# Attention: SP begins all loads and stores of an image at its first step, behind a wait for mixing

## Chip, cores and metric

The kernel runs on one core of one Trainium2 chip. The metric is the device time of one execution in microseconds (us); the time before is 3401.68 us, the median of three runs (3399.16 to 3410.80).

## The reference, cut to what matters

64 images of 224 x 224 are cut into 14 x 14 patches and turned into tokens, 32 text tokens are joined, attention and a quantized feed-forward layer follow. The change is in the attention part:

```python
def attn(x, ...):                      # x: (64, 228, 192), 12 heads of 16
    q, k, v = split(x @ qkv_w.T + qkv_b)
    qgr, kgr = qr(q).Q, qr(k).Q        # orthonormal columns, per image and head
    dots = einsum('bhnd,bhmd->bhnm', qgr, kgr)
    attn_g = dots * dots * scale
    mixed = einsum('oc,bcnm->bonm', conv_w, concat([attn_g, attn_g], 1)) + conv_b
    out = einsum('bhnm,bhmd->bhnd', softmax(mixed), v)
    return out @ proj_w.T + proj_b
h = h + attn(layernorm(h), ...)        # this sum is written out for the next stage
```

## The kernel before

The stages run one after the other: tokens, a resampling pass, qkv, the factors of the QR (`factor`), attention (`attend`), feed-forward (`ffn`). q and k of an image, the inverse factors (`rinv`) and v lie in device memory between the stages.

`attend` walks over 64 images, numbered g = 2i + b. An image has six steps (q = 0 to 5), each for 40 queries. All engines run the same walk (`attention_walk`, L931) in queues of their own that meet at semaphores. `before(i, b, n)` and `after(i, b, n)` name the image n places earlier or later. In image g:

- **PE.** Each step does `mix` (L1205), which mixes the heads, then `turn` of the step before (transposes of the probabilities). `outputs` weighs, lays, scales back and projects images g-1 (parts 0 and 1, in steps 4 and 5) and g-2 (parts 2 to 5, in steps 0 to 3). `dots` (L1192) works ahead on g+1 (steps 0 and 1) and g+2 (steps 4 and 5), and `on` (L1177) at step 2 multiplies q and k of g+2 by their factors. `mix` of step 0 waits for all four groups of relays of its image.
- **DVE.** `lows` (row minima of the mixed scores, L1412), `copies`, and at step 4 `residual` of g-2 (L1435). `residual` needs h of its image loaded and the store before last out of the same `res` buffer.
- **ScalarE (ACT).** `exps`, and `squares` (L1332), which write the squared dots of group k to `by_head[k]`: groups 1 to 3 of g+1 at steps 0 to 2, group 0 of g+2 at step 5.
- **GpSimd (POOL).** First `relay` (L1143) for g+1: 24 DMAs, six for each group k, that lay `by_head` out by query in `by_query`. A relay waits for its squares and for all mixes up to image g-1, since these read the same buffer. Then `widen` of v for g (L1135), then `blocks` for g+3 (L1127), which needs `rinv` of g+3 to be loaded and `on` of g+2 to be done. Only then does its next image begin.
- **SP** issues all loads and stores. In image g: `store` of g-2, which waits for `res_done`, so for `residual` of g-2 at step 4 (L1084); then `load_h` of g (three transfers), `load_qk` of g+3 (q and k, then rinv in two), `load_v` of g+2 (two). These queue behind the store's wait.

Most tiles of an image have two buffers, chosen by b.

Of the kernel before, what the change touches and what calls it, by code (L numbers as in the profile page):

```python
# [25 lines left out]
B = 64  # L26
# [896 lines left out]
NQ = SLOTS // 2  # L923
# [7 lines left out]
def attention_walk(eng, image):  # L931

    image(0, 0)
    image(0, 1)
    image(1, 0)
    with eng.Fori(1, B // 2 - 2) as i:
        image(i, 1)
        image(i + 1, 0)
    image(B // 2 - 2, 1)
    image(B // 2 - 1, 0)  # L940
    image(B // 2 - 1, 1)


def before(i, b, n=1):
    for _ in range(n):
        i, b = (i, 0) if b else (i - 1, 1)
    return i, b


def after(i, b, n=1):  # L950
    for _ in range(n):
        i, b = (i + 1, 0) if b else (i, 1)
    return i, b


def exists(i, b):
    return not isinstance(i, int) or 0 <= 2 * i + b < B


def attend(nc, io, tokens, scratch):  # L960
# [5 lines left out]
    with ExitStack() as ctx:  # L966
# [6 lines left out]
        def sem(name):  # L973
            return ctx.enter_context(nc.semaphore("d_" + name))

        def two(make, name, *a):
# [41 lines left out]
        dots_done, squared, mixed, lows_done, exp_done, turned, turned_out = (sem(n) for n in (  # L1018
            "dots_done", "squared", "mixed", "lows_done", "exp_done", "turned", "turned_out"))
        weighed, raw_done, laid, inv_done, scaled, returned, o_t_done, projected, res_done = (sem(n) for n in (  # L1020
            "weighed", "raw_done", "laid", "inv_done", "scaled", "returned", "o_t_done", "projected", "res_done"))
        fence, pool_fence = sem("fence"), sem("pool_fence")
        block = ctx.enter_context(nc.Block())
        tiles = ((0, T0), (1, T1))
        CONSTS, ZEROED, SETUP, PADS = 16 * 21, 4, 14, 8
# [11 lines left out]
        def atleast0(value):  # L1037
            return max(value, 0) if isinstance(value, int) else value
# [9 lines left out]
        @block.sync  # L1048
        def _(sp):
            for tile, name in ((ident, "ident"), (out_w, "out_w"), (head_of, "head_of")):  # L1050
                sp.dma_start(tile[:], io[name]).then_inc(const_in, 16)
            sp.wait_ge(zeroed, ZEROED)
            for tile, name in ((mix_raw, "mix"), (mix_scale, "mix_scale"), (mix_here, "mix_here")):
                for s in range(2):
                    for f in range(2):
                        to, of = HALF_ROWS * s + SUB * HG * f, ROWS1 * f
                        sp.dma_start(tile[to:to + SUB * HG], io[name][of:of + SUB * HG]).then_inc(const_in, 16)
                    to = HALF_ROWS * s + USED
                    sp.dma_start(tile[to:to + 1], io[name][ONE_ROW:ONE_ROW + 1]).then_inc(const_in, 16)

            def load_qk(i, b):
                g = 2 * i + b
                sp.wait_ge(on_done, atleast0(g - 1))
                sp.dma_start(qk_t[b][:], scratch["qk_t"][g]).then_inc(qk_in[b], 16)
                sp.wait_ge(blocks_done, atleast0(g - 1))
                for t in range(2):
                    sp.dma_start(rinv[b][:, 2 * t:2 * t + 2, :], scratch["rinv"][t, g].rearrange("f c d -> c f d"))\
                      .then_inc(rinv_in[b], 16)

            def load_v(i, b):  # L1070
                g = 2 * i + b
                sp.wait_ge(v32_done, atleast0(g - 1))
                sp.dma_start(v[b][:, 0], scratch["v"][g, 0:T0]).then_inc(v_in[b], 16)
                sp.dma_start(v[b][0:T1, 1], scratch["v"][g, T0:N]).then_inc(v_in[b], 16)

            def load_h(i, b):
                g = 2 * i + b
                sp.dma_start(h[b][:, 0, :], img[g, 0:HALF_N]).then_inc(h_in[b], 16)
                sp.dma_start(h[b][0:NP - HALF_N, 1, :], img[g, HALF_N:NP]).then_inc(h_in[b], 16)
                sp.dma_start(h[b][NP - HALF_N:, 1, :], io["txt"][g]).then_inc(h_in[b], 16)  # L1080

            def store(i, b):
                g = 2 * i + b
                sp.wait_ge(res_done, g + 1)  # L1084
                for t in range(2):
                    sp.dma_start(h2[g, HALF_N * t:HALF_N * t + HALF_N], res[b][:, t, :]).then_inc(stored[b], 16)

            load_qk(0, 0)
            load_qk(0, 1)
            sp.wait_ge(setup, SETUP)  # L1090
            load_v(0, 0)
            load_v(0, 1)
            load_qk(1, 0)

            def image(i, b):
                if exists(*before(i, b, 2)):
                    store(*before(i, b, 2))
                load_h(i, b)
                if exists(*after(i, b, 3)):
                    load_qk(*after(i, b, 3))  # L1100
                if exists(*after(i, b, 2)):
                    load_v(*after(i, b, 2))

            attention_walk(sp, image)
            for b in range(2):
                store(B // 2 - 1, b)
            for b in range(2):
                sp.wait_ge(stored[b], 32 * B // 2)
# [723 lines left out]
def build(nc, io, out):  # L1832
    tokens = nc.dram_tensor("s_tokens", (PAIRS, 128, 2 * D), F32, kind="Internal").ap()
    scratch = scratch_tensors(nc)
    with nc.sbuf_tensor("far", [128, 2], F32) as far:
        used = tokenize(nc, io, tokens, far)
        resample(nc, io, tokens, far)
    clear_semaphores(nc, used)
    qkv(nc, io, tokens, scratch)
    factor(nc, scratch)  # L1840
    attend(nc, io, tokens, scratch)
    ffn(nc, io, scratch, out)
# [103 lines left out]
```

## Time and profile before

| | before |
|---|---|
| median of 3 runs | 3401.68 us |
| profiled execution: its own time | 3396.65 us |
| profiled execution: span | 3395.0 us |
| busy share of the span: PE, DVE, ACT, POOL | 80%, 68%, 57%, 29% |
| attention, first mix of image 0 to last work | about 1267 to 2897 us |
| mean granted clock of PE over the span | 0.857 of 2.4 GHz |

The profile is of one execution. Its times are microseconds from the start of the span. Each group of rows below is named where it is read.

### The profile page before, as it was taken

How to read it: one execution, taken by the hardware profiler on the slowest of the kernel's cores; microseconds unless marked ns; L12 is line 12 of the kernel's file. 1: busy time of each engine (PE TensorE's matmuls, PEld its weight loads, DVE VectorE, ACT ScalarE, POOL GpSimd, SP SyncE). 2: the span in 40 equal slices, each digit the busy share in tenths (PEclk: the TensorE clock that was granted, in tenths of full speed). 3: DMA queues.
4: the chain of work that ended last, by engine and by line, in shares of the span. 5: the costliest groups of instructions: out<-in, count | busy, mean ns of one | idle time of the engine just before them, and what ended most of it. 6: DMA issues, size and time to landing. Idle time of an engine off the chain costs nothing. (4 is left out here: it accounts for less than half of the span.)

```text
span 3395.0 us, 83056 instructions
## 1 busy us (share of the span) xinstructions
PE 2714.6 (80%) x28296; PEld 1580.9 (47%) x28296; DVE 2310.4 (68%) x4462; ACT 1919.6 (57%) x3844; POOL 987.1 (29%) x1739
## 2 busy tenths in 40 slices
PE   7888887499991029989889898898989888577776
PEld 3434433377770015545545455455545454345454
DVE  7999999444546936656656566565666556688888
ACT  5666666133330016666766666666766665477776
POOL 0000000000000045556555555565565653000000
PEclk9888889699995557888988888888999889788988
DMA  2222221144444034545555555555555553122222
GB/s 67 64 66 66 65 64 61 53 132 133 130 131 57 0 92 123 146 130 145 143 138 142 139 139 145 138 146 131 140 149 139 146 132 90 53 76 70 76 70 70
DMA packets 338595, 356.24 MB, mean 105 GB/s; under 512 B 187211, under 2 KB 270252, under 8 KB 338414
## 3 DMA queue, kind: packets, MB, share of 16 engines
q0 software_dynamic: 125920, 180.22, 19.9%
q1 hardware_dynamic: 172446, 164.13, 17.3%
q10 hardware_dynamic: 40176, 11.21, 1.5%
q8 instruction: 30, 0.49, 0.1%
q14 instruction: 23, 0.19, 0.0%
HBM read 114.51 MB, written 71.96 MB: 55 GB/s over the span
## 5 line engine op out<-in xcount | busy, mean ns | idle before, releaser
L1152 POOL DMA_DIRECT2D d_by_query<-d_by_head x1536 | 884.9, 585 | 113.7 <-issue 55.8
L1412 DVE TENSOR_REDUCE d_low<-d_mix_ps 128x2 f32<-128x456 f32 x768 | 449.9, 628 | 644.5 <-PE d_mix_ps L1215 644.5
L1344 ACT ACTIVATE d_prob<-d_mix_ps,d_low 128x228 f32<-128x228 f32 x1536 | 567.0, 452 | 418.4 <-DVE d_low L1412 418.3
L1215 PE MATMUL d_mix_ps<-d_by_query,d_mix_w 64*64 64x456 f32 x3072 | 437.1, 641 | 171.1 <-DMA d_by_query<-d_by_head 124.1
L1422 DVE COPY d_prob_t<-d_turn_ps 128x480 f32<-128x480 f32 x768 | 465.4, 648 | 0.8 <-PE d_turn_ps L1229 0.8
L1336 ACT ACTIVATE d_by_head<-d_dots_ps 120x1368 f32<-120x1368 f32 x256 | 335.9, 1312 | 108.4 <-PE d_dots_ps L1200 104.0
L1229 PEld LDWEIGHTS d_turn_ps<-d_ident,d_prob 60*128 60x128 f32 x6144 | 244.3, 152 | 323.9 <-issue 323.9
L1622 PE MATMUL e_hid_ps<-e_part,e_w1q 96*128 96x384 bf16 x1368 | 286.1, 356 | 86.1 <-DVE e_part L1775 86.1
L1200 PE MATMUL d_dots_ps<-d_k_on,d_q_on 16*120 16x228 f32 x3072 | 303.4, 417 | 9.0 <-issue 5.8
L1229 PE MATMUL d_turn_ps<-d_ident,d_prob 60*128 60x60 f32 x6144 | 298.7, 244 | 0.9 <-DVE d_prob_t L1422 0.9
L1187 PE MATMUL d_dots_ps<-d_qk_t,d_rinv_wide 32*32 32x228 f32 x3072 | 90.9, 403 | 211.9 <-DVE d_mix_w L1405 210.2
L1200 PEld LDWEIGHTS d_dots_ps<-d_k_on,d_q_on 16*120 16x120 f32 x3072 | 194.2, 199 | 93.1 <-issue 88.2
L1215 PEld LDWEIGHTS d_mix_ps<-d_by_query,d_mix_w 64*64 64x64 f32 x3072 | 93.1, 143 | 305.4 <-issue 305.4
L205 PE MATMUL a_off_ps<-a_conv_w,a_patch_t 128*128 128x512 f32 x392 | 234.9, 729 | 0.0
L1622 PEld LDWEIGHTS e_hid_ps<-e_part,e_w1q 96*128 96x128 bf16 x1368 | 139.1, 105 | 184.3 <-issue 94.4
L1689 ACT ACTIVATE e_act<-e_hid_ps,e_b,e_w_scale 128x384 f32<-128x384 f32 x228 | 152.1, 667 | 71.7 <-PE e_hid_ps L1622 66.4
L1131 POOL TENSOR_TENSOR d_rinv_wide<-d_rinv,d_odd_of 96x128 f32<-96x128 f32 x64 | 25.0, 391 | 571.9 <-DMA d_rinv<-s_rinv 545.4
L1246 PE MATMUL d_out_ps<-d_prob_t,d_v 128*32 128x240 f32 (+1 forms) x3072 | 185.3, 374 | 1.4 <-DVE d_res L1440 0.7
L659 PE MATMUL b_qk_ps<-b_w,b_normed_t 97*128 97x384 f32 (+3 forms) x512 | 180.2, 494 | 0.6 <-ACT b_normed_t L707 0.6
L424 POOL MEMSET r_ones<- 1x128 f32 x1 | 0.2, 194 | 618.0 <-POOLq L112 618.0
L1187 PEld LDWEIGHTS d_dots_ps<-d_qk_t,d_rinv_wide 32*32 32x32 f32 x3072 | 47.9, 112 | 237.3 <-issue 227.2
L1595 POOL DMA_DIRECT2D out<-e_res x38 | 20.9, 550 | 459.1 <-DVE e_res L1797 459.1
(168 smaller groups left out, 4354.8 us busy)
## 6 DMA issues: line engine op xcount, KB each, us to landing
d_by_query<-d_by_head POOLq DMA_DIRECT2D x1536, 106.9 KB, 3.6
s_qk_t<-b_qk_t SPq DMA_DIRECT2D x64, 342.0 KB, 3.0
d_qk_t<-s_qk_t SPq DMA_DIRECT2D x64, 342.0 KB, 5.9
a_window<-windows SPq DMA_DIRECT2D x49, 306.0 KB, 2.8
a_patch_t<-patches_t SPq DMA_DIRECT2D x49, 256.0 KB, 2.9
s_h<-d_res SPq DMA_DIRECT2D x128, 85.5 KB
e_h<-s_h SPq DMA_DIRECT2D x38, 288.0 KB, 3.6
e_h_again<-s_h SPq DMA_DIRECT2D x38, 288.0 KB, 2.9
```

The lines of the kernel that those rows point to most:

```text
L205: last = nc.tensor.matmul(out[:, 0:hi - lo], patch_t[b][:, c, u, :], conv_w[:, c, lo:hi], start=False, stop=c == 1)
L659: last = nc.tensor.matmul(qk_ps[t][0:rows, 0:2 * D], normed_t[b][0:C + 1 - c, c, T0 * t:T0 * t + rows], w[0:C + 1 - c, c, 0:2 * D], start= ...
L1152: pool.dma_start(by_query[b][to:to + HG * (SUB - 1) + 1:HG], by_head[k][SLOTS * SUB * s:SLOTS * SUB * (s + 1), slot, :]).then_inc(relayed[ ...
L1200: last = nc.tensor.matmul(dots_ps[0:ROWS_P, slot, N * t:N * t + N], q_on[b][rows, bank, HALF_N * t:HALF_N * t + ROWS_P], k_on[b][rows, ban ...
L1215: last = nc.tensor.matmul(mix_ps[s][to:to + HALF_ROWS, 0:2 * N], mix_w[rows:rows + HALF_ROWS, :], by_query[b][rows:rows + HALF_ROWS, 2 * q ...
L1229: last = nc.tensor.transpose(view(turn_ps[u][:, 4 * SUB * H * t + 2 * SUB * c + SUB * s:], [4 * SUB, H], [1, SUB]), prob[q % 2][s][rows, c ...
L1246: last = nc.tensor.matmul(natural(out_ps[rows:rows + QUAD, NPAD * (r - lo):]), v32[b][0:keys, t, x, :], prob_t[b][0:keys, t, x, :], start= ...
L1336: nc.scalar.activation(by_head[k][:], dots_ps[0:ROWS_P, :, 0:2 * N], ACT.Square).then_inc(squared, 1)
L1344: last = nc.scalar.activation(prob[q % 2][s][:, c, 0:N], mix_ps[s][:, N * c:N * c + N], ACT.Exp, scale=-1.0, bias=low[q % 2][:, s, c:c + 1])
L1412: nc.vector.tensor_reduce(low[q % 2][:, s, :], mix_ps[s][:, 0:2 * N].rearrange("p (c n) -> p c n", c=2), AX_X, ALU.min).then_inc(lows_done, 1)
L1422: nc.vector.tensor_copy(prob_t[b][:, :, :, at:at + 4 * SUB], view(turn_ps[u][:], [4 * SUB * H, 2], [4 * SUB, H], [1, 4 * SUB]))\
L1622: last = nc.tensor.matmul(hid_ps[f % 3][:, 0:T], w1q[:, c, 128 * f:128 * f + 128], part[b][:, r, c, :], start=(r, c) == (0, 0), stop=(r, c ...
```

## The change

`SP`'s part of one image is put in another order. It begins with a wait until all mixes of the images before g are done (`mixed` at 6g), and one increment of a semaphore nobody waits for (`sp_fence`). Then it issues `load_qk` of g+3 (as before), `load_v` of g+1 (before: g+2), `store` of g-3 (before: g-2) and `load_h` of g-1 (before: g). The prologue no longer loads v of image 1; the end stores image 61 and loads h of image 63 after the walk. Nothing changes on the other engines.

```diff
-        fence, pool_fence = sem("fence"), sem("pool_fence")
+        fence, pool_fence, sp_fence = sem("fence"), sem("pool_fence"), sem("sp_fence")
...
             load_v(0, 0)
-            load_v(0, 1)
             load_qk(1, 0)
 
             def image(i, b):
-                if exists(*before(i, b, 2)):
-                    store(*before(i, b, 2))
-                load_h(i, b)
+                sp.wait_ge(mixed, NQ * (2 * i + b))
+                sp.sem_inc(sp_fence)
                 if exists(*after(i, b, 3)):
                     load_qk(*after(i, b, 3))
-                if exists(*after(i, b, 2)):
-                    load_v(*after(i, b, 2))
+                if exists(*after(i, b)):
+                    load_v(*after(i, b))
+                if exists(*before(i, b, 3)):
+                    store(*before(i, b, 3))
+                if exists(*before(i, b)):
+                    load_h(*before(i, b))
 
             attention_walk(sp, image)
+            store(B // 2 - 2, 1)
+            load_h(B // 2 - 1, 1)
             for b in range(2):
                 store(B // 2 - 1, b)
```

## Rows read from the trace of the kernel before

**Rows 1.** Windows of three stages: busy time (instructions) by engine, granted clock, DMA share, GB/s.

```profile
640.00:1040.00 400.00, 381.71 (x4864) 282.87 (x4864) 185.70 (x704) 144.05 (x257) 5.99 (x4) 0.97 0.46 125
1267.13:1321.88 54.75, 49.72 (x512) 24.54 (x513) 26.47 (x46) 31.64 (x62) 27.70 (x50) 0.59 0.40 110
1321.88:2848.40 1526.52, 1366.37 (x18597) 773.91 (x18595) 936.22 (x1769) 1008.18 (x2011) 896.34 (x1583) 0.89 0.54 141
```

**Rows 2.** Windows of single images, first mix to the next image's first mix.

```profile
1321.88:1343.27 21.39, 20.44 (x309) 11.81 (x307) 15.26 (x29) 16.38 (x34) 12.97 (x23) 1.00 0.62 162
2225.86:2247.02 21.16, 20.40 (x310) 11.80 (x307) 15.34 (x29) 16.49 (x33) 14.61 (x26) 1.00 0.61 161
2429.74:2450.90 21.16, 20.40 (x310) 11.80 (x307) 15.34 (x29) 16.50 (x33) 14.72 (x26) 1.00 0.60 159
2273.94:2300.92 26.98, 26.75 (x307) 14.65 (x307) 15.38 (x29) 15.44 (x32) 14.72 (x26) 0.73 0.48 131
2350.47:2379.46 28.99, 28.99 (x307) 15.69 (x307) 15.39 (x29) 15.44 (x32) 14.72 (x26) 0.65 0.44 122
```

**Rows 3.** Timeline of PE, its mixes from the last of one image on.

```profile
2243.53 1.00 PE L1215 MATMUL d_mix_ps<-d_by_query,d_mix_w 64*64 64x456 f32 x8
2247.02 0.99 PE L1215 MATMUL d_mix_ps<-d_by_query,d_mix_w 64*64 64x456 f32 x8
2250.37 1.00 PE L1215 MATMUL d_mix_ps<-d_by_query,d_mix_w 64*64 64x456 f32 x8 [0.28 <-ACT d_prob L1344]
...
2260.39 1.00 PE L1215 MATMUL d_mix_ps<-d_by_query,d_mix_w 64*64 64x456 f32 x8 [0.21 <-ACT d_prob L1344]
2264.69 0.99 PE L1215 MATMUL d_mix_ps<-d_by_query,d_mix_w 64*64 64x456 f32 x8
2273.94 1.80 PE L1215 MATMUL d_mix_ps<-d_by_query,d_mix_w 64*64 64x456 f32 x8 [5.70 <-DMA d_by_query<-d_by_head]
2279.34 1.80 PE L1215 MATMUL d_mix_ps<-d_by_query,d_mix_w 64*64 64x456 f32 x8
```

**Rows 4.** Waits from 1321.88 to 2848.40: us in total, times, longest.

```profile
POOL d_rinv_wide L1131 <- DMA d_rinv<-s_rinv: 545.4, 59, 12.9
...
PE d_mix_ps L1215 <- DMA d_by_query<-d_by_head: 122.2, 33, 8.6
```

**Rows 5.** Timeline, lines of SP's queue and of POOL around the same images.

```profile
2249.77 0.39 POOL L1131 TENSOR_TENSOR d_rinv_wide<-d_rinv,d_odd_of 96x128 f32<-96x128 f32 x1 [8.90 <-DMA d_rinv<-s_rinv]
2250.84 10.38 POOL L1152 DMA_DIRECT2D d_by_query<-d_by_head  x18 [0.68 <-issue]
...
2261.14 0.79 SPq L1086 DMA_DIRECT2D s_h<-d_res  x2
2262.53 3.45 POOL L1152 DMA_DIRECT2D d_by_query<-d_by_head  x6 [1.32 <-issue]
2265.53 2.13 SPq L1067 DMA_DIRECT2D d_rinv<-s_rinv  x2
2265.97 0.52 POOL L1140 COPY d_v<-d_v 128x384 f32<-128x384 f32 x1
2268.55 0.38 SPq L1074 DMA_DIRECT2D d_v<-s_v  x1
```

**Rows 6.** Timeline of ACT, squares of groups 0 and 3 for one image.

```profile
2243.74 1.31 ACT L1336 ACTIVATE d_by_head<-d_dots_ps 120x1368 f32<-120x1368 f32 x1 [0.47 <-PE d_dots_ps L1200]
...
2253.50 1.31 ACT L1336 ACTIVATE d_by_head<-d_dots_ps 120x1368 f32<-120x1368 f32 x1
```

**Rows 7.** DMA from 1321.88 to 2848.40: volume; landing of relays (L1152), of rinv (L1067).

```profile
DMA packets 193475, 215.29 MB, mean 141 GB/s; under 512 B 117039, under 2 KB 158519, under 8 KB 193458
...
DMA to landing us min/median/max: 2.3/3.6/10.5
...
DMA to landing us min/median/max: 2.5/3.9/8.8
```

**Rows 8.** Waits of SP's queue, the same stretch.

```profile
SPq L1086 <- DVE d_res L1440: 1105.2, 61, 28.0
```

**Rows 9.** Lines of POOL, the same stretch: busy us, mean ns of one, idle before.

```profile
L1152 POOL DMA_DIRECT2D d_by_query<-d_by_head x1462 | 841.9, 584 | 79.0 <-issue 55.8 <-PE d_mix_ps L1215 15.0 <-ACT d_by_head L1336 8.0
```

## Prediction

> **What bounds the kernel now.** I read the stages first. Attention is the long one: from image 2 to the start of image 63 it lasts 1526.52 us for 61 images, 25.0 us each, and no engine is full: the granted clock of TensorE is 0.89 and the DMA engines are 54% busy [rows 1]. Then I laid single images side by side. Seven of the 61 take 21.5 us or less, with the clock at 1.00 (2.4 GHz) in each of those shown; others take 27 to 29 us, at 0.65 to 0.73, so mostly at 1.2 GHz [rows 2]. The work is the same in both: DVE is busy 15.3 to 15.4 us in each. The reader is to see that images differ by waiting and by clock, not by work.
>
> The chain of a clean image is mix (PE), lows (DVE), exps (ACT), then the next mix: 3.34 us a step, 4.30 us where weighing lies between two mixes, and 3.49 us from the last mix to the next image's first [rows 3]. Four steps of 3.34 with one of 4.30 and one of 3.49 make 21.15 us, the floor.
>
> The waits say what breaks it. PE's `mix` stood 122.2 us, in 33 pieces, until `d_by_query` had landed, the relays that GpSimd issues [rows 4]. After such a wait the steps take 5.40 us in place of 3.35 until the clock is back [rows 3]. GpSimd in turn stood 545.4 us in 59 pieces, 9.2 us in each image, until `d_rinv` had landed, ahead of `blocks` [rows 4]. That load is issued by SP only behind the store of image g-2, which waits for `residual` at step 4 of image g, and behind three loads of h and one of qk. So the order of SP's queue holds GpSimd's queue, and that holds the relays.
>
> One image shows it with times [rows 3, 5, 6]. The last mix of an image starts at 2243.53 and ends near 2244.5; from then the relays of the image after next might go. But GpSimd sits until 2249.77 for d_rinv, starts relaying at 2250.84 and ends at 2265.97. PE wants the data 3.49 us after the last mix at 2264.69, at 2268.2, and gets it at 2273.94: 5.7 us late, 8.0 us after the last relay was issued. The 8.0 us has a second cause. The usual time from issue to landing of a relay is 3.6 us, the worst 10.5 [rows 7], and SP's burst of ten transfers (2261.14 to 2268.9) lies exactly on the last relays. By the usual 3.6 us they would have landed at 2269.6.
>
> **The change part by part.** *Gate.* SP's wait on `mixed` at 6g and the fence add two instructions on a queue which is idle: it stood 1105.2 us for `residual` [rows 8]. I cost them at nothing. Behind the gate on SP are all its transfers; who waits for them comes next.
>
> *The wait for the residual in front of the loads* is gone. `store` is now of image g-3, whose residual was made in image g-1, so that wait is over on arrival. The same holds for `load_qk` (its `on` ran in image g-1) and for `load_v` of g+1 (its `widen` stands on GpSimd ahead of the relays of this image). So SP issues all ten transfers at once behind the gate.
>
> *Loads.* qk and rinv for g+3 come first behind the gate. In the example rinv of the image that begins at 2247.02 moves from 2265.53 [rows 5] to about 2245, some 20 us earlier. GpSimd reaches `blocks(g+3)` only after its 24 relays, some 17 us behind the gate, and rinv lands in 2.5 to 8.8 us [rows 7]. So the 9.2 us on GpSimd fall to nothing. h and v go the other way, about 4 us later than now, from step 4 of one image to the head of the next. v for g+1 is needed about 37 us later; h for g-1 is loaded in image g and used at step 4 of g+1; the store of g-3 must be over by the same point. Each has more than 15 us against a burst that now takes 8 to 10 us. The prologue loads v of image 1 later, behind qk of image 3, and it too is used only after relays. The tail adds one store and one load of h behind it (issue 0.3 to 0.8 us a line [rows 5]), in front of residuals that come over 10 us later. I cost both at nothing; if a cover failed, it would be one landing, up to 8 us once.
>
> *Relays.* They now start when square 0 is out: 2243.74 + 1.31 = 2245.05 [rows 6], plus the 0.7 us that GpSimd takes before a first relay, 2245.7. 24 issues of 0.584 us [rows 9] are 14.0 us, and one pause of 1.3 us as now; the squares 1 to 3 are ready before their turn (the last at 2254.81, its turn is about 2257). The last is issued at 2261.0 and lands 3.6 us later at 2264.6. PE wants it at 2268.2. Slack 3.6 us, where there was a lateness of 5.7. GpSimd's round, 14.0 + 1.3 + 0.7 + 0.5 + 0.4 = 17 us, is below 21.2 us, so it doesn't become the bound.
>
> *The collision moves.* The burst now lies on relays 0 and 1. From both sides: below, their landing is free, since nothing waits for a relay until the last. Above, all relays are pushed back and the last lands 10.5 us after its issue, at 2271.5, 3.3 us late. I take the value near the bottom: one image moves 215.29/61 = 3.53 MB, and 141 GB/s at a share of 0.54 means some 261 GB/s for full engines, so 13.5 us of traffic [rows 1, 7]. That fits into the 16.5 us from 2244.5 to the last issue, though burst and relays start together.
>
> *The sum.* 61 images at 21.2 us are 1293 us against 1526.5: 233 us less. Of this, 122 us are the waits [rows 4]; the other 111 us are steps at 1.2 GHz. They should go with the waits: images with no wait hold 1.00, and the stage from 640 to 1040 us, where PE is busy for 381.7 of 400 us, holds 0.97 [rows 1, 2]. If they didn't, 122 us would be left of the gain. I take 233 less 3 for leftovers. The Trainium skill (TensorE: Matmul & The Clock Gate, HAM oscillation) describes this pairing, DMA waits that make each following stretch of matmuls start cold; by that rule the trace agrees with the larger sum. The profiled execution took 3396.65 us (span 3395.0), so 3167; the median of the runs stands 5 us above it, so **3171 us**.
>
> **The rivals.** *The tail is still late in some images.* For: 3.6 us of slack is no more than one relay's own latency, and landings vary from 2.3 to 10.5 us. Against: the large ones need a burst on the tail. If half of the 233 us stays: 3401.7 - 117 = 3285 us.
>
> *Nothing gained, because transfers are what counts.* The bytes and their engines are unchanged; if an image took what its transfers take, moving them would move only the wait: 3400 us. Against: clean images run at 21.16 us with a DMA share of 0.60 to 0.61, the engines far from full [rows 2]. The Trainium skill (DMA: Bandwidth & Descriptors, Issuing engines are not separate DMA queues) says that transfers issued from SP and GpSimd share the same 16 engines and interleave; by that rule alone the burst costs as much as before wherever it stands.
>
> *Slower: the heads carry the delay to the tail.* If every last relay took 10.5 us, each image would wait 3.3 us and then run three steps cold, at about 2.0 us each: 9 us an image, against 3.8 now, so 61 x 5.2 = 317 us more, 3719 us. It decides from some 10 us of landing, where the wait is long enough to bring the clock down. Against: no burst is near the tail any more.
>
> *Slower: the clock stays low although no wait is left.* Images 0 and 1 run at 0.59 for 54.75 us with PE busy for 49.7 of it [rows 1]. At 29 us an image, as the coldest now [rows 2], it would be 243 us more, 3645 us. Against: image 2, the first with output work on PE, ran at 1.00 from its first mix on [rows 2].
>
> **How the numbers follow.** Chances: the forecast 0.80, late tails 0.11, nothing 0.05, heads delay tails 0.03, clock stays low 0.01. Under about 0.3% (10 us) a measurement can't tell a change of this kernel from none. Faster: the first two, 0.91; same 0.05; slower 0.04. The floor is 21.15 us x 61 and perhaps ten microseconds in the first images: 3155. Upward the range takes in the forecast with a wait of 0.5 us per image (3200) and the better half of the late tails: 3265.
>
> **What would show it.** Right: in the profile after, GpSimd no longer waits for d_rinv; relays start 2 to 3 us after the last mix of an image; SP's burst starts at 1 us after it; PE's wait for d_by_query is below 20 us; the granted clock in attention is 0.98 or more; an image takes 21.2 us. Wrong if PE still waits for d_by_query behind relays that were issued by 17.5 us after the last mix (contention carried over), if GpSimd waits for something new ahead of its relays, or if images without waits run cold.

## The result, and the profile after

| | before | after |
|---|---|---|
| median | 3401.03 us (4 runs) | 3228.97 us (4 runs, 3216.66 to 3233.22) |
| ratio | | 0.9483, 95% interval 0.9450 to 0.9516 |
| profiled execution | 3396.65 us | 3225.75 us (span 3224.1) |
| image 2 to image 63 | 1526.5 us | 1365.0 us |
| an image of these, mean | 25.0 us | 22.4 us |

The change takes 172 us away. The forecast was 3171 us, a gain of 231; the time lies inside the range of 3155 to 3265, 58 us above the forecast. The sign and the main cause were right; a quarter of the expected gain is missing, and most of the experiments look for that quarter. That the time still lies in the range owes something to how the range was drawn: its upper end was set to take in a part of the late tails, a rival with a chance of 0.11, and it is late tails that came.

The windows of the kernel after (us, busy time and instructions by engine in the order PE, PEld, DVE, ACT, POOL, granted clock, DMA share, GB/s): all images from 2 to 63, a clean one, then one that ends in a wait and its successor. They answer to [rows 1, 2].

```profile
1317.20:2682.22 1365.02, 1281.74 (x18598) 736.58 (x18595) 936.38 (x1769) 1004.00 (x2011) 894.49 (x1583) 0.96 0.76 158
2307.72:2328.86 21.14, 20.39 (x310) 11.80 (x307) 15.35 (x29) 16.48 (x33) 14.65 (x27) 1.00 0.78 169
2256.20:2280.63 24.43, 20.47 (x310) 11.84 (x307) 15.35 (x29) 17.79 (x34) 17.95 (x33) 0.96 0.88 164
2280.63:2307.72 27.09, 26.87 (x307) 14.71 (x307) 15.38 (x29) 15.42 (x32) 11.44 (x21) 0.72 0.44 112
```

The reader is to see two things. The clean image is at the floor of 21.15 us that the prediction worked out. And the DMA share rose from 0.54 to 0.76 for the same bytes. A part of this is only that the stretch is shorter; but 0.54 of 1526.5 us are 824 us and 0.76 of 1365.0 are 1037 us, so each packet also took longer.

The waits of the kernel after over the same stretch (us in total, times, longest), to be held against [rows 4]:

```profile
POOL d_by_query L1156 <- ACT d_by_head L1340: 395.6, 67, 9.2
...
POOL d_by_query L1156 <- issue: 39.0, 30, 3.5
PE d_mix_ps L1219 <- DMA d_by_query<-d_by_head: 38.7, 25, 3.6
POOL d_by_query L1156 <- PE d_mix_ps L1219: 30.2, 10, 5.5
```

GpSimd's 545.4 us for `d_rinv` are gone. It now waits for the squares of group 0, that is, it is early. PE's wait for the relays fell from 122.2 to 38.7 us, but not to nothing. Of the 75 us by which 61 images exceed 61 x 21.15, 39 are this wait, and the rest are steps at the lower clock behind some of the waits.

The timeline of one image after, the queues of SP and POOL and PE's mixes (start, duration), answers to [rows 3, 5]:

```profile
2252.71 1.00 PE L1219 MATMUL d_mix_ps<-d_by_query,d_mix_w 64*64 64x456 f32 x8
2253.99 0.32 SPq L1064 DMA_DIRECT2D d_qk_t<-s_qk_t  x1
2255.00 10.37 POOL L1156 DMA_DIRECT2D d_by_query<-d_by_head  x18 [7.02 <-ACT d_by_head L1340]
2258.52 3.48 SPq L1080 DMA_DIRECT2D d_h<-txt  x1
2266.69 3.45 POOL L1156 DMA_DIRECT2D d_by_query<-d_by_head  x6 [1.32 <-issue]
2270.61 0.40 POOL L1135 TENSOR_TENSOR d_rinv_wide<-d_rinv,d_odd_of 96x128 f32<-96x128 f32 x1
...
2273.86 0.99 PE L1219 MATMUL d_mix_ps<-d_by_query,d_mix_w 64*64 64x456 f32 x8
2280.63 1.80 PE L1219 MATMUL d_mix_ps<-d_by_query,d_mix_w 64*64 64x456 f32 x8 [3.21 <-DMA d_by_query<-d_by_head]
```

SP's burst begins 1.3 us and the relays 2.3 us after the last mix of an image, as forecast. The relays are all issued by 2270.14. PE wants them at 2277.35 (3.49 us after the last mix) and gets them at 2280.6: 10.5 us after the last issue, though SP's last issue lay 8 us before that. In the example before it was 8.0 us. No issue of SP is near the tail, but its transfers are: the load of h, issued by 2262.0, counts up its semaphore until 2272.7, after the last relay was issued. The landing line of the relays after, for [rows 7] with 2.3/3.6/10.5, shows it over all images:

```profile
DMA to landing us min/median/max: 2.3/6.2/13.6
```

### The profile page after: what moved, and what is told of

Its sections match the earlier page's. It is cut to its first block and busy times, and to the rows that moved or that the text cites. A ratio compares the mean times of both kernels' runs of the same rounds, so it can differ in the third digit from the quotient of the medians.

```text
span 3224.1 us, 83207 instructions
## 1 busy us (share of the span) xinstructions
PE 2617.1 (81%) x28296; PEld 1536.8 (48%) x28296; DVE 2310.5 (72%) x4462; ACT 1913.8 (59%) x3844; POOL 985.2 (31%) x1739
## 5 line engine op out<-in xcount | busy, mean ns | idle before, releaser
L1219 PE MATMUL d_mix_ps<-d_by_query,d_mix_w 64*64 64x456 f32 x3072 | 399.2, 588 | 99.0 <-ACT d_prob L1348 57.5
L1233 PEld LDWEIGHTS d_turn_ps<-d_ident,d_prob 60*128 60x128 f32 x6144 | 228.0, 142 | 290.5 <-issue 290.5
L1204 PE MATMUL d_dots_ps<-d_k_on,d_q_on 16*120 16x228 f32 x3072 | 282.1, 393 | 9.0 <-issue 5.8
L1233 PE MATMUL d_turn_ps<-d_ident,d_prob 60*128 60x60 f32 x6144 | 280.4, 233 | 0.9 <-DVE d_prob_t L1426 0.9
L1204 PEld LDWEIGHTS d_dots_ps<-d_k_on,d_q_on 16*120 16x120 f32 x3072 | 182.4, 187 | 86.7 <-issue 84.4
L205 PE MATMUL a_mod_ps<-a_conv_w,a_patch_t 128*128 128x352 f32 x392 | 154.8, 521 | 0.0
## 6 DMA issues: line engine op xcount, KB each, us to landing
d_by_query<-d_by_head POOLq DMA_DIRECT2D x1536, 106.9 KB, 6.2
```

What stands on the lines that cost most here:

```text
L205: last = nc.tensor.matmul(out[:, 0:hi - lo], patch_t[b][:, c, u, :], conv_w[:, c, lo:hi], start=False, stop=c == 1)
L1204: last = nc.tensor.matmul(dots_ps[0:ROWS_P, slot, N * t:N * t + N], q_on[b][rows, bank, HALF_N * t:HALF_N * t + ROWS_P], k_on[b][rows, ban ...
L1219: last = nc.tensor.matmul(mix_ps[s][to:to + HALF_ROWS, 0:2 * N], mix_w[rows:rows + HALF_ROWS, :], by_query[b][rows:rows + HALF_ROWS, 2 * q ...
L1233: last = nc.tensor.transpose(view(turn_ps[u][:, 4 * SUB * H * t + 2 * SUB * c + SUB * s:], [4 * SUB, H], [1, SUB]), prob[q % 2][s][rows, c ...
```

## The experiments

Times are medians of four runs or more, ratios are to the kernel before on the same chip. The experiments ran on four chips, and the kernel before took 3385 us there with e1 to e4, 3398 with e5 to e8, 3395 with e9, e10 and e12, 3394 with e11, against 3401 beside the kernel after. A difference in us to after is therefore uncertain by some 15 us; it counts where the ratios differ by more than their intervals, too. The following table has medians over images 3 to 62 in us, counted from the start of the last mix that the relays of an image must wait for (2252.71 above): first relay issued, last relay issued, last relay landed. They are worked out from the start and the landing of each relay in the trace. In an image without waits PE wants the relays at 24.6. PE's wait for them is in us, summed from image 2 to image 63.

| kernel | first relay | last issue | last landing | PE waits for relays | time | ratio (95%) |
|---|---|---|---|---|---|---|
| before | 8.3 | 21.9 | 28.7 | 122.2 | 3401 | |
| after | 2.3 | 16.6 | 24.9 | 38.7 | 3229 | 0.948 (0.945 to 0.952) |
| e1 rinv only | 2.3 | 15.6 | 20.3 | none | 3160 | 0.934 (0.930 to 0.938) |
| e2 hold kept | 12.3 | 25.6 | 30.3 | 139.4 | 3463 | 1.022 (1.017 to 1.027) |
| e3 no gate | 2.3 | 15.6 | 22.5 | none | 3154 | 0.932 (0.928 to 0.936) |
| e4 gate on relays | 2.3 | 16.3 | 24.9 | 25.4 | 3222 | 0.952 (0.948 to 0.956) |
| e5 less qk | 2.3 | 15.8 | 24.8 | 28.8 | 3217 | 0.947 (0.943 to 0.950) |
| e6 gate two steps on | 2.3 | 16.6 | 24.2 | 19.0 | 3207 | 0.943 (0.940 to 0.947) |
| e7 more qk | 2.3 | 16.8 | 25.2 | 51.3 | 3270 | 0.962 (0.958 to 0.967) |
| e8 few small packets | 2.3 | 16.6 | 24.5 | 30.7 | 3227 | 0.952 (0.947 to 0.957) |
| e9 rows in sixteens | 2.3 | 15.6 | 21.6 | 0.3 | 3153 | 0.929 (0.925 to 0.932) |
| e10 only qk at head | 2.3 | 15.6 | 20.3 | none | 3159 | 0.930 (0.927 to 0.933) |
| e12 qk not at head | 2.3 | 15.6 | 23.9 | 11.5 | 3186 | 0.939 (0.936 to 0.942) |
| e11 before in sixteens | 7.1 | 21.1 | 26.3 | 63.6 | 3300 | 0.973 (0.969 to 0.977) |

### Which part of the change made the gain

**e1.** Of before, only the order of the calls in `image` is changed:

```diff
             def image(i, b):
+                if exists(*after(i, b, 3)):
+                    load_qk(*after(i, b, 3))
                 if exists(*before(i, b, 2)):
                     store(*before(i, b, 2))
                 load_h(i, b)
-                if exists(*after(i, b, 3)):
-                    load_qk(*after(i, b, 3))
```

> The order of before, but with the load of q, k and rinv in front of the store, so that rinv comes an image earlier; all ten transfers stay one burst at step 4, on the tail of the relays. Only GpSimd's wait for rinv is gone. Theory W (that wait was the cost): GpSimd waits no more for d_rinv, relays start 2.3 us after the last mix, and most of the gain is there, 3170 to 3240 us. Rival C (the burst on the tail was the cost): relays still land 8 us after the last issue, less than half of the 172 us, 3320 us or more.

Measured 3160 us, 69 us better than the whole change (49 us by the ratios, whose intervals lie apart). GpSimd's wait for d_rinv is gone and nothing else of the change is in it. Windows and landing line of e1:

```profile
1316.95:2607.57 1290.62, 1241.47 (x18598) 718.11 (x18595) 936.29 (x1769) 1003.41 (x2011) 893.90 (x1582) 1.00 0.62 167
...
DMA to landing us min/median/max: 2.4/3.6/7.2
```

61 images take 1290.6 us, 21.16 each, at full clock. The timeline of e1 shows why the burst does no harm there though it stayed at step 4:

```profile
2110.56 3.45 POOL L1152 DMA_DIRECT2D d_by_query<-d_by_head  x6 [1.33 <-issue]
2114.01 0.52 POOL L1140 COPY d_v<-d_v 128x384 f32<-128x384 f32 x1
2114.15 0.81 SPq L1086 DMA_DIRECT2D s_h<-d_res  x2
```

With relays that start in time, the last one is issued at 2114.01 and the burst begins at 2114.15. The collision on the tail, which the prediction named as a second cause, came about only through the first: late relays ran into a burst that had its fixed place. While it lasts it has a price of its own, as e11 shows below.

**e2.** The other half: burst at the head, hold kept.

```diff
             load_v(0, 0)
-            load_qk(1, 0)
...
-                if exists(*after(i, b, 3)):
-                    load_qk(*after(i, b, 3))
                 if exists(*after(i, b)):
                     load_v(*after(i, b))
...
                     load_h(*before(i, b))
+                if exists(*after(i, b, 2)):
+                    load_qk(*after(i, b, 2))
```

> The kernel after, but q, k and rinv of g+2 are loaded in image g as the last of the burst at its head, in place of those of g+3 as the first. The burst is at the head, no transfer of SP is on the tail, yet GpSimd is held for rinv as before. Theory W: relays start 8 us or more after the last mix, and land too late; no more than a quarter of the gain, 3360 to 3450 us. Rival C: most of the gain, 3240 us or less.

Measured 3463 us, slower than before by 2.2%, a little above what was expected of theory W. Its waits:

```profile
POOL d_rinv_wide L1134 <- DMA d_rinv<-s_rinv: 632.4, 60, 15.4
```

The relays land 4.7 us after the last issue, undisturbed, and are still too late, because they begin at 12.3. So the gain of the change is the end of the wait for rinv, and rival C is out: with the tail clear nothing is gained while the hold stays. One reserve: the hold isn't only kept but longer than before (632 against 545 us), since rinv is last in the burst, so e2 doesn't tell what a clear tail would be worth with the hold as it was. e11 below speaks to that.

### Where the missing quarter went

**e3.** The kernel after without its gate:

```diff
             def image(i, b):
-                sp.wait_ge(mixed, NQ * (2 * i + b))
-                sp.sem_inc(sp_fence)
```

> The kernel after without SP's wait for mixing and the fence: q, k and rinv go as soon as their buffers are free (step 2 of the image before), the rest when GpSimd has widened v and the residual is made, near step 4. Theory T1 (what is left in the kernel after is the time in which the DMA engines drain burst and relays that were begun together, 3.53 MB at 160 to 180 GB/s): 0.5 of the 0.89 MB leaves the relays' window, PE waits less for d_by_query than the 38.7 us of after, 3170 to 3200 us. Rival T2 (the tail is late by the relays' own issue and by chance of landing, or whatever is near the tail): no better than after, 3225 us or more.

Measured 3154 us, better than T1 said; PE never waits for relays between images 2 and 63, and these take 1290.6 us in place of 1365.0. The gate, which the prediction had costed at nothing, costs all of this, 75 us between the medians (56 by the ratios). What it costs is the place that it gives to the transfers: q, k and rinv now go at 13.7, on the fourth group of relays, whose median landing rises from 3.9 us in e1 to 6.1; the last comes at 22.5, in time. The other seven go behind the relays' last issue, from 16.6 on.

**e4.** The gate put on the landing of this image's relays:

```diff
-                sp.wait_ge(mixed, NQ * (2 * i + b))
+                for k in range(GROUPS):
+                    sp.wait_ge(relayed[k], 16 * 2 * PER_GROUP * (2 * i + b + 1))
```

> The kernel after, with SP's gate moved ahead: it waits until the relays of its own image g have landed, some 5 us before the last mix of the image before, where the trace of after shows the DMA engines idle. T1: the burst drains before the next relays begin, landings of relays fall from 6.2 us to below 4.5, PE's wait for d_by_query is under 10 us, granted clock 0.99 in attention, 3160 to 3175 us. T2: landings and waits as in after, 3225 us.

T1's forecast failed: 3222 us, near the 3225 of T2. The timeline of e4:

```profile
2104.26 1.00 PE L1220 MATMUL d_mix_ps<-d_by_query,d_mix_w 64*64 64x456 f32 x8
2106.55 13.83 POOL L1157 DMA_DIRECT2D d_by_query<-d_by_head  x24 [5.02 <-ACT d_by_head L1341]
2106.83 0.32 SPq L1064 DMA_DIRECT2D d_qk_t<-s_qk_t  x1
```

The gate didn't open 5 us before the last mix; the burst began 2.6 us after it (median 3.2): relays that land at 24.9 open it late, the burst meets the next relays, and these land late again. This fits any account in which burst and first relays disturb each other; it doesn't tell them apart.

**e5, e7, e8, e6.** Doses of bytes and of packets, and the place. Each is the kernel after with one edit (the lines of e7 that make its tile and semaphore, and e8's branch for images 0 and 1, are left out):

```diff
 # e5
+                if isinstance(g, int) and g < 2:
+                    sp.dma_start(qk_t[b][:], scratch["qk_t"][g]).then_inc(qk_in[b], 16)
+                else:
+                    sp.dma_start(qk_t[b][:, 0:1], scratch["qk_t"][g][:, 0:1]).then_inc(qk_in[b], 16)
-                sp.dma_start(qk_t[b][:], scratch["qk_t"][g]).then_inc(qk_in[b], 16)
 # e7
                 sp.dma_start(qk_t[b][:], scratch["qk_t"][g]).then_inc(qk_in[b], 16)
+                sp.wait_ge(more_in[b], 16 * i)
+                sp.dma_start(more[b][:], scratch["qk_t"][g]).then_inc(more_in[b], 16)
 # e8, from image 2 on
-                    sp.dma_start(rinv[b][:, 2 * t:2 * t + 2, :], scratch["rinv"][t, g].rearrange("f c d -> c f d"))
+                    sp.dma_start(rinv[b][0:16, 2 * t:2 * t + 2, :],
+                                 scratch["rinv"][t, g].rearrange("f c d -> c f d")[0:16])
 # e6
-                sp.wait_ge(mixed, NQ * (2 * i + b))
+                sp.wait_ge(mixed, NQ * (2 * i + b) + 2)
```

> The kernel after, but from image 2 on only the first of the four pieces of q and k is loaded, 0.086 in place of 0.342 MB; the rest of the tile is left from images 0 and 1, so that part of the computation is left out. Theory T1 (drain): the last landing of an image's relays comes (0.256 MB at some 190 GB/s) 1.3 us earlier, 23.6 us after the last mix in place of 24.9, which gets below the 24.6 at which PE wants it: most of the 74 us of excess over 21.15 us an image goes, 3170 to 3190 us. T2 (chance of landing): 3210 us or more.

> The kernel after, with q and k of each image loaded a second time into a tile that nobody reads, 0.342 MB more in the burst. T1: last landing 1.8 us later at 26.7 us, PE waits 2 us in each image and the clock falls more often: 3330 to 3450 us. T2: 3225 to 3250 us.

> The kernel after, but from image 2 on only 16 of the 96 rows of rinv are loaded (the others are left from images 0 and 1, so that part of the computation is left out): 320 of the burst's 384 packets of 64 bytes gone, 0.02 MB. T1 in bytes: nothing, 3210 to 3235 us. Rival P (it is the number of packets that counts; the burst has about 1160): landing a quarter of 4.6 us earlier, 3170 to 3195 us.

> The kernel after, SP's gate two mixes later, so that the burst begins some 8 us after the last mix, on groups 1 and 2 of the relays. T1 (bytes in the window count, not their place in it): the last landing stays near 24.9 us, time within 20 us of after, 3200 to 3240. Rival H (the harm is that burst and first relays start together): 3160 to 3180. Rival N (the nearer the tail the worse): 3260 us or more.

e5 takes 0.256 MB out of each burst and the last landing stays at 24.8 us; 3217 us, 12 less than after, which is no clear difference. e7 puts 0.342 MB in and it moves by 0.3 us, to 25.2; 3270 us, far below the 3330 that T1 gave as the least, but 41 us above after. So bytes taken out of the burst gain nothing and bytes put in cost less than T1 said; T1, which divides bytes by one rate, falls. (A median near 24.6 can hardly move and the time still change: of 60 images the last relay lands later than 24.6 in 35 in after, 42 in e7, 34 in e5, 25 in e6, 19 in e12, 1 in e9.) e8 takes 320 packets of 64 bytes out: 24.5 us, 3227 us, no change within the noise, so neither is it the count of these packets. e6 moves the burst onto groups 1 and 2: 24.2 us and 3207 us, 22 us below after, though the intervals of the two ratios still overlap, and 53 above e3 (GpSimd waits 14.0 us for rinv in it). So the first relays are nothing special (rival H is out) and nearer the tail isn't worse (N is out).

**e10 and e12.** What is it in the burst, then? e10 gives e1 the gate in front of `load_qk`, so q, k and rinv are at the head and v, store and h at step 4. e12 has `load_qk` in front of the gate, so that of the burst only v, store and h are behind it. (The line that makes the semaphore is left out.)

```diff
 # e10, against e1
             def image(i, b):
+                sp.wait_ge(mixed, NQ * (2 * i + b))
+                sp.sem_inc(sp_fence)
                 if exists(*after(i, b, 3)):
                     load_qk(*after(i, b, 3))
 # e12, against after
-                sp.wait_ge(mixed, NQ * (2 * i + b))
-                sp.sem_inc(sp_fence)
                 if exists(*after(i, b, 3)):
                     load_qk(*after(i, b, 3))
+                sp.wait_ge(mixed, NQ * (2 * i + b))
+                sp.sem_inc(sp_fence)
```

> Gate and load of q, k and rinv at the head as in after; the store, h and v in the places of before (step 4, behind the residual). E: q, k and rinv have 96 rows and go over all engines, so they do no harm at the head: 3150 to 3175 us. Rival O (any overlap with the first relays harms): 3190 us or more.

> The kernel after with the gate behind load_qk: q, k and rinv go ahead as soon as their buffer is free, v, store and h stay behind the gate at the head. E: the transfers of 100, 114 and 82 rows are the harm and still meet the first relays: 3200 to 3240 us. Rival O': with 0.37 MB less at the head half of the loss goes, 3195 us or less.

e10 is at the floor (3159 us, last landing 20.3): 0.37 MB at the head does no harm. In e12, with the 0.51 MB of v, store and h at the head, the last landing is 23.9. Its time of 3186 us is 14 us better than theory E's best; 43 of the 75 us go, as rival O' said. e12 is no clean test, though. Its q, k and rinv go at 13.7, on the fourth group of relays, as in e3, where the last landing rose from 20.3 to 22.5 by it; and its v, store and h start 1.6 us earlier than in after. Largely free of the first is the median landing of the relays of groups 1 and 2: 5.2 and 5.5 us in e12, 6.4 and 7.0 in after, 3.6 and 3.9 in e10. So v, store and h at the head are enough to delay the relays, q, k and rinv alone are not, and how much these add when they come with the others stays open.

**e9.** The same bytes in the same order, cut otherwise (the lines that count the added increments are left out):

```diff
-                sp.dma_start(v[b][0:T1, 1], scratch["v"][g, T0:N]).then_inc(v_in[b], 16)
+                for lo, hi in ((0, 96), (96, T1)):
+                    sp.dma_start(v[b][lo:hi, 1], scratch["v"][g, T0 + lo:T0 + hi]).then_inc(v_in[b], 16)
...
-                sp.dma_start(h[b][:, 0, :], img[g, 0:HALF_N]).then_inc(h_in[b], 16)
-                sp.dma_start(h[b][0:NP - HALF_N, 1, :], img[g, HALF_N:NP]).then_inc(h_in[b], 16)
+                for lo, hi in ((0, 112), (112, HALF_N)):
+                    sp.dma_start(h[b][lo:hi, 0, :], img[g, lo:hi]).then_inc(h_in[b], 16)
+                for lo, hi in ((0, 80), (80, NP - HALF_N)):
+                    sp.dma_start(h[b][lo:hi, 1, :], img[g, HALF_N + lo:HALF_N + hi]).then_inc(h_in[b], 16)
...
                 for t in range(2):
-                    sp.dma_start(h2[g, HALF_N * t:HALF_N * t + HALF_N], res[b][:, t, :]).then_inc(stored[b], 16)
+                    for lo, hi in ((0, 112), (112, HALF_N)):
+                        sp.dma_start(h2[g, HALF_N * t + lo:HALF_N * t + hi], res[b][lo:hi, t, :]).then_inc(stored[b], 16)
```

> The kernel after, with the same bytes in the same order, but SP's transfers of 114, 82 and 100 rows are cut into 112 + 2, 80 + 2 and 96 + 4 rows (16 issues in the burst in place of 10). Theory E (a transfer of 114 rows runs on 6 DMA engines and one of 82 on 2, always the same ones, and there the relays queue): the burst is over sooner, landings of relays fall from 6.2 us to below 4.5, the last one at 22 us or earlier, PE's wait for d_by_query below 5 us: 3145 to 3175 us. Rival P2 (the 768-byte packets as such): nothing gained, 3210 us or more.

Measured 3153 us, as fast as e3. Windows and landing line of e9:

```profile
1318.47:2612.16 1293.69, 1242.00 (x18597) 718.22 (x18595) 935.62 (x1769) 1003.40 (x2011) 894.33 (x1583) 1.00 0.75 166
...
DMA to landing us min/median/max: 2.7/5.1/10.7
```

The burst still begins on the first relays, with as many bytes and five more transfers (15, not the 16 that were announced), and the loss is gone: last landing 21.6 in place of 24.9. One expectation of E missed: the median landing is 5.1 us and not below 4.5. The relays still suffer from the burst (the DMA share is 0.75, nearly as in after), and the last lands 1.3 us later than in e1; but that is in time.

What lies behind this? The trace names no DMA engine, but it keeps the time of each increment of a transfer's semaphore. Of a transfer of 128, 96 or 32 rows 16 increments come one by one. Of a transfer of 114 rows one comes as its issue ends and only 6 come later; with 82 rows it is 2, with 100 rows 10. So the two stores of a burst of after make 14 increments, v (128 and 100 rows) 27 and h (114, 82, 32 rows) 26; in e9 they make 38, 37 and 54. The Trainium skill (DMA: Bandwidth & Descriptors, Why a DMA increments its semaphore by 16 and not by 1) states that such a transfer runs on the largest number of engines up to 16 that divides its rows, and that these are always the lowest-numbered ones. By that rule 114 rows give 6 engines, 82 give 2 and 100 give 10, while 96, 112 and 80 give 16. The counts of the trace agree with these numbers; that it is always the same engines, no run here shows. e9, e10 and e5 come out as the theory says, and e12 partly.

The relays bear it out as well. Of the 96 increments of a burst's first relay group, the 48th comes at 7.6 us in after and at 7.4 in e9, but the 96th at 13.7 and at 10.4 (medians, on the clock of the table). Most parts land alike and a few land late, as is to be expected if a few engines carry the burst. One rival is left that no run separates: 15 issues take longer than 10, from 1.3 to 9.7 us in e9 against 1.3 to 6.1 in after, so the burst of e9 is also thinner. Against it speaks e6, whose burst is spread as wide, from 8.2 to 16.6 us, and still costs 53 us, though there it lies nearer the tail.

**e11.** The same cuts in the kernel before.

> The kernel before with the rows cut in sixteens as in e9, order and places of its transfers unchanged: the burst still lies on the last relays and GpSimd is still held for rinv. E with the wait for rinv: the landing after the last issue falls by some 2 us, the relays still begin 8 us after the last mix, so a part of the gain only, 3250 to 3350 us. Rival: if the spread over engines were all of the trouble, 3160 to 3180 us; if only the wait for rinv, 3380 us or more.

Measured 3300 us against 3394 on the same chip, as expected of both causes together: the last landing after the last issue falls from 6.8 to 5.2 us in the medians of the table, a little less than the 2 us expected, and GpSimd is still held:

```profile
POOL d_rinv_wide L1135 <- DMA d_rinv<-s_rinv: 444.5, 59, 13.3
```

## Why the prediction was right, and where a term was off

- **What bounds the kernel.** Right, and e1 and e2 show it: ending GpSimd's wait for rinv gives the whole gain, the gap on the tail alone gives none. "The 8.0 us has a second cause" was right for the kernel before (e11 gains 94 us by the row counts alone, with the hold left in place), but e1 shows that this collision hung on the first cause: with relays in time it costs nothing.
- **The chain and its floor.** Right: 21.15 us in clean images, and 21.16 us in the mean of all 61 in e1, e3 and e10.
- **Loads.** Right: no row of the waits after names rinv, v, h or the store.
- **Relays.** Start at 2.3 us and end of issue were right (17.5 us after the last mix in the working, 16.6 in the median). That the last lands 3.6 us later was not: 8.3 us between the medians.
- **The collision moves.** This is the step that failed. It took 3.53 MB an image, a capacity of 261 GB/s and so 13.5 us, and concluded that burst and relays fit into the window. Two readings were wrong in it. The capacity came from dividing 141 GB/s by a share of 0.54, as if a packet took the same time on a busy machine. No window shown here comes near 261 GB/s. The kernel after shows a share of 0.94 at 166 and at 152 GB/s while its relays drain, in these windows of the image above:

```profile
2256.00:2262.00 6.00, 5.72 (x78) 3.29 (x75) 4.28 (x10) 4.93 (x10) 6.00 (x12) 1.00 0.71 151
2262.00:2270.00 8.00, 7.53 (x125) 4.45 (x122) 6.42 (x13) 6.64 (x15) 6.68 (x12) 1.00 0.94 166
2270.00:2276.00 6.00, 6.00 (x104) 3.40 (x100) 3.50 (x7) 3.76 (x8) 1.01 (x3) 1.00 0.94 152
```

  GpSimd issues 106.9 KB each 0.584 us, 183 KB per us, so at these rates a backlog does not shrink while it issues. The measured end of the relays shows it: 24.9 us after the last mix, where the working had 21.1. And the step counted the bytes of all transfers alike, where their cut into rows decides (e9 against after, 76 us between the medians, 67 by the ratios).
- **The sum.** Of the 230 us, the stretch gave 161.5 (1526.5 to 1365.0), 69 less. The rest of the span gave 9 us that the sum did not count, most of it in the first two images; hence 59 us between the profiled executions and 58 to the median. That the steps at 1.2 GHz "should go with the waits" held: where the wait went, the clock came back (1.00 in e1, e3, e9, e10).
- **The rivals.** "The tail is still late in some images" is what happened, at some 60% of its size (72 of the 117 us). It was given 0.11; its argument against, that long landings need a burst on the tail, is refuted: the burst, though issued at the head, lasts until 18.2 us after the last mix (landing of its last load, in the median), and the backlog of the head is carried to the tail. That is the mechanism of the rival on the slower side too, though its price was overstated, since the last landing misses by 0.3 us in the median and not by 3.3. The rival from the rule on shared engines is out in its size (3400 us): e1, e3, e9 and e10 move or cut the same transfers and lose nothing. What holds of it is that a burst can cost time at the head as well as on the tail.

## What to carry to other kernels

Look at what stands in front of a load in its queue, not only at when its data is needed: a store's wait at the head of SP's queue held GpSimd's queue, and that one held TensorE, with the clock lost on top. Reordering two calls (e1) was worth 6.6% of the time; a gate that bundles all transfers behind one event cost 75 us (56 by the ratios), because it makes them meet the transfers that the critical path needs. And before a burst's bytes are called hidden, look at its row counts: 112 + 2 rows beat 114.

## What the runs showed of the hardware

**Bytes per time are no constant of the DMA engines.** In the stretch of 61 images the relays' 161 MB took 40.5% of the engines' time before; in the kernel after and in e1 (packets, MB, share):

```profile
q0 software_dynamic: 117116, 161.08, 60.1%
...
q0 software_dynamic: 117055, 161.03, 46.8%
```

The stretches differ in length, so the shares must be turned into time first: 40.5% of 1526.5 us are 618 us, 46.8% of 1290.6 are 604, but 60.1% of 1365.0 are 820. Before and e1 thus agree; in after the same bytes took a third longer. A share of 0.54 therefore doesn't mean that half of the throughput is free.

**The clock.** The prediction supposed that a long wait brings the clock down. Short ones can, too. In the kernel after PE waited 1.97 us for its relays at 1542.75 and kept 2.4 GHz, and waited 1.75 us at 1869.62 and went on at 1.2 GHz for three steps (each mix 1.80 us in place of 1.00):

```profile
1542.75 1.00 PE L1219 MATMUL d_mix_ps<-d_by_query,d_mix_w 64*64 64x456 f32 x8 [1.97 <-DMA d_by_query<-d_by_head]
1546.09 0.99 PE L1219 MATMUL d_mix_ps<-d_by_query,d_mix_w 64*64 64x456 f32 x8 [0.26 <-ACT d_prob L1348]
...
1869.62 1.80 PE L1219 MATMUL d_mix_ps<-d_by_query,d_mix_w 64*64 64x456 f32 x8 [1.75 <-DMA d_by_query<-d_by_head]
1875.03 1.80 PE L1219 MATMUL d_mix_ps<-d_by_query,d_mix_w 64*64 64x456 f32 x8
```

So in this kernel the same small wait costs 2 us or 8, and the sum over images of such waits has a spread: the four runs after lie 16.6 us apart, the four of e3, which has none, 5 us.
